# Decay copies first in ScalarE's order, and a group norm's small operations in two-tensor form

### What does this kernel compute?

```python
w = jnp.exp(-jnp.exp(time_decay + jnp.tanh(xw @ td_w1) @ td_w2))   # the decay
def step(s, rkvw):
    r_t, k_t, v_t, w_t = rkvw
    a = k_t[..., :, None] * v_t[..., None, :]
    out = jnp.einsum('bhi,bhij->bhj', r_t, u * a + s)
    s = a + w_t[..., :, None] * s
    return (s, out)
_, out = jax.lax.scan(step, s0, rkvw)
og = out.reshape(b, l, h, s_)                                      # group norm, one group a head
m = og.mean(-1, keepdims=True)
va = ((og - m) ** 2).mean(-1, keepdims=True)
og = ((og - m) / jnp.sqrt(va + 1e-05)).reshape(b, l, e) * gn_w + gn_b
x1 = x + og * g @ Wo.T
```

### What was edited?

Four things. ScalarE copies the first decay chunk of the next step in the last slot of a step, ahead of that slot's other work, where it stood at the start of the next step. Its copies of pieces from slots 2, 6 and 10 come two slots later instead of one, and so behind the decay copies of slots 4, 8 and 12. Its job A_PV moves from slot 7 to slot 8, behind the decay copy there. And three tensor_scalar operations of the group norm on VectorE become scalar_tensor_tensor, with a broadcast column as second operand; the columns are set once in each layer.

```diff
-ACT_SLOTS = [[], [G_PG, D_XT], [A_PK, C_OT], [D_FR], [], [D_FK], [], [A_PV, C_GNT], [], [], [A_PD1], [A_PD2],
+ACT_SLOTS = [[], [G_PG, D_XT], [A_PK, C_OT], [D_FR], [], [D_FK], [], [], [A_PV, C_GNT], [], [A_PD1], [A_PD2],
              [A_PR, V_NORM2], [V_LN1], [F_XT], [F_W1]]
...
+ROOT_MAGIC = float(np.array([0x5F3759DF], np.uint32).view(np.float32)[0])
...
+        eps, zero, magic = (small[:, 256 + i:257 + i] for i in range(3))
...
                     for g in range(NG):
-                        if st.first_t == -1 and g == FIRST_DECAY_AT:
+                        if st.ahead and g == (FIRST_DECAY_AT if st.first_t < 0 else NG - 1):
                             next_decay(1 - st.parity, st.n(-1), 0)
                         if st.wkv and g % 4 == 0:
-                            if g > 0 or st.first_t > 0:
+                            if g > 0:
                                 next_decay(st.parity, st.n(0), g // 4)
                             next_r(st, g // 4)
                         if st.first_t < B:
-                            for p in st.pieces(g - 1):
-                                read_piece(st, p)
+                            for p in st.pieces():
+                                if g == p.slot + (2 if p.slot in (2, 6, 10) else 1):
+                                    read_piece(st, p)
...
+                for at, value in ((eps, EPS), (zero, 0.0), (magic, ROOT_MAGIC)):
+                    prepare(dve.memset(at, value))
...
-                    then(dve.tensor_scalar(half.bitcast(I32), x.bitcast(I32), 1, None, ALU.logical_shift_right))
-                    then(dve.tensor_scalar(y.bitcast(I32), half.bitcast(I32), -1, 0x5F3759DF, ALU.mult, ALU.add))
+                    then(dve.scalar_tensor_tensor(out=half.bitcast(I32), in0=x.bitcast(I32), scalar=1,
+                                                  in1=zero.bitcast(I32).broadcast_to(list(half.shape)),
+                                                  op0=ALU.logical_shift_right, op1=ALU.bitwise_or))
+                    then(dve.scalar_tensor_tensor(out=y.bitcast(I32), in0=half.bitcast(I32), scalar=-1,
+                                                  in1=magic.bitcast(I32).broadcast_to(list(half.shape)),
+                                                  op0=ALU.mult, op1=ALU.add))
...
-                            dve.tensor_scalar(hve, hvar, 1.0 / S, EPS, ALU.mult, ALU.add).then_inc(s["hve"], 1)
+                            dve.scalar_tensor_tensor(out=hve, in0=hvar, scalar=1.0 / S,
+                                                     in1=eps.broadcast_to(list(hvar.shape)),
+                                                     op0=ALU.mult, op1=ALU.add).then_inc(s["hve"], 1)
```

More of the change, by code:

```diff
@@ L716, in body @@
                         pe.wait_ge(s["weights"], up_to(layer, 16 * 2, 16 * 2))
-                        pe.wait_ge(s["ready"], up_to(layer, 14, 14))
+                        pe.wait_ge(s["ready"], up_to(layer, 17, 17))
                     if st.first_t == -1:
@@ L740, in _ @@
                 act.wait_ge(s["zeros"], up_to(layer, 5, 5))
-                act.wait_ge(s["ready"], up_to(layer, 14, 14))
+                act.wait_ge(s["ready"], up_to(layer, 17, 17))
                 def normalise(st, n, which, x, out):
@@ L975, in prepare @@
                     made[0] += 1
-                    dve.wait_ge(s["ready"], up_to(layer, 14, made[0]))
+                    dve.wait_ge(s["ready"], up_to(layer, 17, made[0]))
+                for at, value in ((eps, EPS), (zero, 0.0), (magic, ROOT_MAGIC)):
+                    prepare(dve.memset(at, value))
                 for c in range(NC):
```

### Where does the old version spend its time?

One profiled execution on the slowest core, in us unless ns is written; L12 is line 12 of the kernel. 1 busy time (PEld: TensorE's weight loads), 2 busy tenths in 40 slices (PEclk: granted clock), 3 DMA queues, 4 the chain that ended last, 5 costly groups with the idle time before them and its releaser, 6 DMA issues. The chain is left out here.

```text
span 3167.1 us, 38449 instructions
## 1 busy us (share of the span) xinstructions
PE 2834.4 (89%) x13736; PEld 1795.6 (57%) x13736; DVE 1685.5 (53%) x2496; ACT 940.6 (30%) x1807; POOL 1118.0 (35%) x879
## 2 busy tenths in 40 slices
PE   5889998999797999999999999867989989997977
PEld 3456556556454565665656656535656655664545
DVE  1576778777741433433334334214777777777622
ACT  1223223322221432433424334212222333232212
POOL 1666656665520000000000000014765666565400
PEclk9989999999898999999999999978999999998989
DMA  4555444444523200000000000043444444445224
GB/s 162 156 147 140 112 118 126 119 118 98 160 68 121 113 14 24 6 30 16 14 29 1 29 22 1 7 165 92 129 128 118 125 120 116 110 126 144 77 87 153
DMA packets 136764, 288.23 MB, mean 91 GB/s; under 512 B 10993, under 2 KB 54001, under 8 KB 135553
## 3 DMA queue, kind: packets, MB, share of 16 engines
q1 hardware_dynamic: 136576, 285.74, 31.2%
HBM read 241.70 MB, written 44.02 MB: 90 GB/s over the span
## 5 line engine op out<-in xcount | busy, mean ns | idle before, releaser
L1117 DVE TENSOR_TENSOR_SCAN r_ring<-V,r_ring 128x512 f32<-128x512 f32 x512 | 594.3, 1206 | 164.6 <-ACT V L865 152.5
L939 POOL TENSOR_TENSOR r_ring<-r_ring,r_kT 128x1020 f32<-128x1020 f32 x256 | 603.1, 2356 | 0.0
L953 POOL TENSOR_TENSOR r_ring<-r_ring,r_rT 128x1024 f32<-128x1024 f32 x96 | 226.1, 2356 | 228.7 <-DVE r_ring L1117 228.7
L1587 POOL TENSOR_TENSOR l_xnew<-l_xtok,l_b 128x512 f32<-128x512 f32 x16 | 20.0, 1269 | 770.8 <-DMA x_after<-l_xnew 729.1
L928 POOL TENSOR_TENSOR r_m<-r_m,r_ext 128x1024 f32<-128x1024 f32 x80 | 174.1, 2176 | 308.0 <-DVE r_m L1097 308.0
L1516 ACT ACTIVATE l_probs<-l_probs,l_small 128x512 f32<-128x512 f32 x256 | 182.5, 714 | 281.2 <-DVE l_small L1618 281.0
L1613 DVE CUSTOM_DVE_ANT_0 l_probs<-V,l_maskb 128x512 f32<-128x512 f32 x256 | 166.7, 688 | 179.8 <-PE V L1317 179.5
L1301 PE MATMUL D<-l_xnT,l_w 128*128 128x256 f32 x1024 | 238.9, 388 | 6.4 <-ACT l_xnT L1568 6.4
L1377 PE MATMUL D<-l_w,l_hidden 128*128 128x512 f32 x512 | 234.8, 604 | 0.0
L1301 PEld LDWEIGHTS D<-l_xnT,l_w 128*128 128x128 f32 x1024 | 191.9, 192 | 73.7 <-issue 46.6
L1122 DVE TENSOR_TENSOR r_ring<-r_ring,O 128x1024 f32<-128x1024 f32 x160 | 195.4, 1221 | 11.7 <-ACT O L875 6.3
(11 more groups left out here) (196 smaller groups left out, 4522.2 us busy)
## 6 DMA issues: line engine op xcount, KB each, us to landing
r_ring<-v_rows SPq DMA_DIRECT2D x256, 512.0 KB
x_after<-r_xr SPq DMA_DIRECT2D x16, 512.0 KB, 6.8
l_w<-in_l_w SPq DMA_DIRECT2D x2, 4096.0 KB, 25.3
v_rows<-r_vb SPq DMA_DIRECT2D x256, 31.9 KB
r_xin<-in_x SPq DMA_DIRECT2D x8, 512.0 KB, 7.2
r_gc<-in_ctxT SPq DMA_DIRECT2D x8, 512.0 KB, 10.8
r_xr<-in_x SPq DMA_DIRECT2D x8, 512.0 KB, 7.7
l_xtok<-x_after SPq DMA_DIRECT2D x8, 512.0 KB, 3.7
```

What stands on the lines that cost most here:

```text
L939: pool.tensor_tensor(kv[:, :, 1:T], kv[:, :, 1:T], kT[parity][:, c:c + 1, 0:T - 1].broadcast_to([P, 4, T - 1]), ALU.mult).then_inc(s["kv"], 1)
L953: pool.tensor_tensor(ring[g % RING][:, :, :], ring[g % RING][:, :, :], rT[st.parity][:, g // 4:g // 4 + 1, :].broadcast_to([P, 4, T]), ALU ...
L1117: dve.tensor_tensor_scan(half, wrep[:, :], half, 0.0, ALU.mult, ALU.add)\
```

### What were the times without the change?

| | before |
|---|---|
| time, median (range) of three runs | 3172.88 us (3164.45 to 3174.94) |
| profiled execution: its own time, and its span | 3168.9 us, 3167.1 us |
| mean granted TensorE clock, share of full speed | 0.956 |
| PE busy | 2834.4 us (89%) |
| DVE busy | 1685.5 us (53%) |
| POOL busy | 1118.0 us (35%) |
| ACT busy | 940.6 us (30%) |

### What was predicted before the run?

TensorE was taken to set the pace in the recurrent layers, nine tenths busy. Tanh loss 12, step 0 loss 2 and group norm gain 9 summed to +5 us: 3177 us, range 3150 to 3198 us.

### Did it help?

Change in run time: +0.28%.

The change made the kernel slower by a little: 3181.33 us (median of 20 runs, 3172.45 to 3190.32) against 3172.22 us (20 runs of before, 3162.81 to 3178.24), a ratio of 1.0028 with a 95% interval of 1.0018 to 1.0038.

The account below looks back on a forecast made before the run.

Parts of the forecast that it names:

- The tanh starts later: At step ends on ScalarE: tanh starts 0.7 to 1.1 us later behind the decay copy, 12 x 1.0, about 12 us lost.
- VectorE's waits for the decay copy are slack: Recurrent layers: VectorE's scans idle 73.5 us in the first layer's stretch for ScalarE's decay copies, mostly without holding TensorE.
- the counter-case: Regained VectorE time frees ring and GpSimd earlier, 15 us a layer off TensorE's waits: 3148 us; chance of faster 0.27.
- The group norm gets faster: Group norm on VectorE: if the two-tensor form does not wait for GpSimd, 2.2 us go per disturbed step.
- The bound of 8 to 10 us: Most TensorE can get back from its group norm waits (3.8 and 1.3 us in one layer), over two layers.
- The later copies of the weight products in step 0: Step 0: later reads can hold a product piece for some 2 us, a loss.

### Why was the prediction right, and where it was wrong?

The forecast was 3177 us (a loss of 5 us on the 3172.88 us then measured, so rather 3178), a little slower, within 3150 to 3198 us; the kernel went from 3172.22 to 3181.33 us. The main cause of the loss is that ScalarE's decay copy for the next step now stands ahead of the tanh that TensorE waits for at a step's end. With that one exchange undone and the rest of the change kept, the kernel took 3165.64 us, 12 us less by the ratios to before (1.0028 against 0.999); in a second pair of kernels, with the weight products' copies put back in both, it was 7 us (1.0018 against 0.9996).

- **The tanh starts later (said: 12 step ends at about 1.0 us, 12 us lost). Right.** In the changed kernel's trace the tanh started 0.63 to 1.24 us after its input was ready instead of 0.04 us, at ten of twelve step ends, 8.6 us in sum. The copy must wait for the step's last scan, which ended at 717.38 where the tanh's input was ready at 717.25, and then the decay and a piece are copied ahead of the tanh; TensorE had only a sum over the heads of 0.64 us to do meanwhile. By the trace the term is thus somewhat large; the two comparisons of times, 12 and 7 us, stand on both sides of it.
- **VectorE's waits for the decay copy are slack (said: mostly). Right.** The scans' waits for it fell from 152.5 to 37.7 us, and the kernel got slower; the counter-case, that a fifth of each layer's 73.5 us would come off TensorE's waits, did not come. With the decay copy put back behind the tanh they were still only 54.8 us, and the time was 0.999 of before (0.998 to 1.0). VectorE did not gain that time either: its idle time as a whole was 1481.6 us before and 1493.9 us after, as other waits took the place, among them 43.4 us (0.9 before) for the group norm's scale and shift on ScalarE, which the change moves one slot later.
- **The group norm gets faster (said: 8 to 10 us back in two layers). This step failed.** The prediction took it that the two-tensor form does not wait for GpSimd. It does: the first operation took 2.40 us in ten of sixteen steps, as the old form did, and ended 0.08 us after GpSimd's multiplication each time (a start at 642.41 and 2.40 us beside GpSimd's 642.39 and 2.34 us). In the six steps without such a multiplication beside it, it took 0.22 to 0.23 us. So the form gained nothing; the new second tensor lies in SBUF like the first. TensorE's wait for the group norm was 8.7 us after and 9.9 us before. The Trainium skill, page "SBUF — State Buffer", section "Who interferes with whom", says that a VectorE instruction with two SBUF inputs contends with a GpSimd instruction that reads SBUF, and that a tensor_scalar can in a two-port mode; the 2.40 us on both forms agree with that, though which mode the old form ran in is not shown. What the step could have been worth was tested apart: with the nine later operations of the chain left out, 2.3 us a step, the kernel took 0.17% or about 5 us less (nearly nothing to 10 us by the intervals), and TensorE's wait for the group norm, 8.7 us, was gone. The bound of 8 to 10 us was thus of the right size; the gain was not there.
- **The later copies of the weight products in step 0 (said: some 2 us). Right in mechanism, too small.** These are products of two weight matrices that TensorE makes in spare slots of the first layer. TensorE waited 4.07 us for a bank that an idle ScalarE could have emptied, and the next product took 5.40 us instead of 3.70 us at a granted clock of 0.68 of full speed: 5.8 us in that step. With these copies alone put back, the step took 90.0 us as before, and not 95.9. Part came back in the next step, which ran 2.8 us shorter than before, for a reason that stays open; in the whole time the effect is not resolved, 3 us less in one pair of kernels and 2 us more in the other.

The sum was +5 us from 12 + 2 - 9. By the trace it is 8.6 + 5.8 - 0 = 14.4 us, of which step 1 gives 2.8 us back; the measured 9.1 us leave some 2.5 us that I cannot place. So the forecast came as close as it did partly by luck: the gain that did not come and the loss in step 0 that was too small outweigh the first loss that was too large, and only what step 1 gave back and the part that I cannot place bring the sum near. What the rest of the change (later copies of the other pieces, ScalarE's jobs A_PV and C_GNT a slot later) does by itself is not resolved: with both costly parts undone the ratio was 0.9996 (0.9982 to 1.0009).

### What carries over to other kernels?

Before moving a copy ahead in an engine's fixed order, ask what then stands behind it, and who waits for that: here a 0.6 us copy for an engine with slack went ahead of the one result that the bounding engine was idle for, and it brought its own wait for a scan along. A large wait of an engine that does not bound (152 us here) says little, and when it shrinks, other waits of that engine can take its place; the bounding engine's own waits (37 us for the tanh, 10 us for the group norm) are the budget. And a buffer with a single copy should be emptied in the order in which its next writer comes, not by a uniform delay.

### What did the runs show of the hardware?

A small VectorE operation with two inputs in SBUF can last until a GpSimd operation beside it ends. It is not only the inverse root: an addition of 128x4 numbers, both inputs in SBUF, takes 0.17 us at the median of 32, and up to 1.58 us in the kernel before. The timelines of the kernel before, first VectorE, then GpSimd:

```profile
829.69 1.58 DVE L1045 TENSOR_TENSOR r_e<-r_e,r_corner 128x4 f32<-128x4 f32 x1 [0.86 <-ACT r_e L768]
```

```profile
828.91 2.34 POOL L953 TENSOR_TENSOR r_ring<-r_ring,r_rT 128x1024 f32<-128x1024 f32 x1 [4.37 <-DVE r_ring L1117]
```

The addition ends at 831.27, GpSimd's multiplication at 831.25. The scans, which take one input from PSUM and one from SBUF, stay at 1190 to 1225 ns in all 512 cases while GpSimd multiplies beside many of them. In these traces such a wait stands as a long busy time, not as idle time with a releaser; it shows when an operation's shortest and longest duration are compared.
